# Rebuilding the prologue of a fused selective-scan and mixture-of-experts kernel: six chunks of batch 0 first, batch 1 prepared over six steps

**Profiler page.** How to read it: one execution, slowest core, us unless ns; L and a number is a source line. 1 busy time by engine, 2 the same in 40 slices (tenths; PEclk the granted TensorE clock), 3 DMA queues, 4 the chain that set the end, 5 groups by cost and what they waited for, 6 DMA issues and landing times.

```text
span 221.9 us, 3068 instructions
## 1 busy us (share of the span) xinstructions
PE 203.6 (92%) x1014; PEld 164.9 (74%) x1014; DVE 191.3 (86%) x277; ACT 91.5 (41%) x149; POOL 164.9 (74%) x116
## 2 busy tenths in 40 slices
PE   7695869698799899999999999999999999999992
PEld 3243546587688688888888888888888888888871
DVE  2899845899997999999999998999999999999963
ACT  2698317921533353443434343434343434343310
POOL 4249805968667799999999999998896969696520
PEclk9998599999999999999999999999999999999999
DMA  6919003120215447171725344544526164310005
GB/s 199 337 58 251 0 11 95 50 73 22 95 51 173 123 164 252 24 240 49 211 73 190 107 153 109 154 122 139 172 93 192 68 192 133 113 62 3 0 0 189
DMA packets 14589, 26.31 MB, mean 119 GB/s; under 512 B 1645, under 2 KB 4142, under 8 KB 14574
## 3 DMA queue, kind: packets, MB, share of 16 engines
q1 hardware_dynamic: 14302, 25.86, 38.0%
q10 hardware_dynamic: 272, 0.26, 0.3%
HBM read 24.93 MB, written 1.18 MB: 118 GB/s over the span
## 4 chain that ended last, share of the span: by engine, by line
PE 71%; DVE 14%; issue 5%; POOL 4%; DMA 3%; ACT 1%; POOLq 1%; DVEq 0%; SPq 0%
PE ps L732 35%; PE ps L760 22%; PE ps L769 11%; DVE ps L596 4%; PE ps L700 2%; POOL xn L321 2%; DMA xt<-x 1%; DMA w_r<-w 1%; POOL bx L309 1%; DVE hc L605 1%; DVE gate L579 1%; PE ps L691 1%; DVE stats L514 1%; DVE proj L551 1%; DVE rt L530 1%
## 5 line engine op out<-in xcount | busy, mean ns | idle before, releaser
L596 DVE TENSOR_TENSOR_SCAN ps<-ps,bx 128x512 f32<-128x512 f32 x64 | 78.3, 1223 | 1.0 <-POOL bx L309 1.0
L309 POOL TENSOR_TENSOR bx<-u,bb 128x1024 f32<-128x1024 f32 x31 | 74.4, 2400 | 0.0
L441 ACT ACTIVATE ps<-delta,A 128x512 f32<-128x512 f32 x64 | 44.1, 689 | 65.4 <-DVE hc L605 65.4
L760 PE MATMUL ps<-w_r,hid 128*128 128x256 f32 x272 | 64.6, 380 | 2.4 <-POOL hid L339 2.4
L339 POOL TENSOR_TENSOR hid<-ag,qs 128x512 f32<-128x512 f32 x34 | 44.1, 1296 | 27.5 <-DVE ag L620 27.2
L732 PE MATMUL ps<-xh,wg_h 128*128 128x512 f32 x136 | 60.5, 445 | 0.6 <-DVE qs L613 0.6
L760 PEld LDWEIGHTS ps<-w_r,hid 128*128 128x128 f32 x272 | 49.0, 190 | 9.1 <-issue 3.8
L732 PE MATMUL ps<-xh,wg_l 128*128 128x512 f32 x136 | 53.8, 396 | 0.0
L732 PE MATMUL ps<-xl,wg_h 128*128 128x512 f32 x136 | 53.5, 393 | 0.0
L605 DVE TENSOR_TENSOR hc<-ps,cc 128x512 f32<-128x512 f32 x64 | 44.2, 691 | 2.2
L452 ACT ACTIVATE th<-ps 128x512 f32<-128x512 f32 x34 | 20.3, 597 | 40.1 <-PE ps L732 40.1
(11 more groups left out here) (72 smaller groups left out, 110.6 us busy)
## 6 DMA issues: line engine op xcount, KB each, us to landing
bb<-rows SPq DMA_DIRECT2D x32, 256.0 KB, 3.9
cc<-rows SPq DMA_DIRECT2D x32, 256.0 KB, 3.7
w_r<-w SPq DMA_DIRECT2D x17, 384.0 KB, 3.1
out<-xt SPq DMA_DIRECT2D x4, 256.0 KB, 2.2
xt<-x SPq DMA_DIRECT2D x1, 512.0 KB, 5.5
xt<-x ACTq DMA_DIRECT2D x1, 256.0 KB, 3.6
xt<-x SPq DMA_DIRECT2D x1, 256.0 KB, 3.3
dsk<-dskip SPq DMA_DIRECT2D x1, 128.0 KB, 6.6
```

The costliest lines, as they stand in the source:

```text
L309: pool.tensor_tensor(bx[:, s % 2, :, :], u[:, :, tokens(b)], bs[:, None, :].to_broadcast([P, KC, L]), ALU.mult).then_inc(bx_ready, KC)
L441: act.activation(ps[:, DA + kc, :], delta[:, kc, tokens(b)], ACT.Exp, scale=A[:, kc * N + n:kc * N + n + 1]).then_inc(dA_ready, 1)
L596: dve.tensor_tensor_scan(ps[:, DA + kc, :], ps[:, DA + kc, :], bx[:, s % 2, kc, :], 0.0, ALU.mult, ALU.add).then_inc(scanned, 1)
L760: last = pe.matmul(acc(b)[:, j, :], hid[:, k % 2, j * P:(j + 1) * P], w_r[:, m % WS, 2 * KC * P:], start=first and j % 2 == 0, stop=True, ...
```

**Timings so far.**

| | before |
|---|---|
| median of 3 runs | 223.91 us (223.67 to 224.48) |
| the profiled execution, own time | 224.14 us |
| its span | 221.9 us |
| mean granted TensorE clock | 0.985 of full speed |
| busy: TensorE / VectorE / GpSimd / ScalarE | 203.6 / 191.3 / 164.9 / 91.5 us |
| up and gated products, three groups of 136 | 60.5 + 53.8 + 53.5 us |
| down products, 272 | 64.6 us |
| scans on VectorE, 64 | 78.3 us, 1223 ns each |

**Task.**

```python
def _L0_attn_ref(x, W_xproj, W_dt, b_dt, A_log, D):
    A = -jnp.exp(A_log)
    x_dbl = jnp.einsum('bld,kd->blk', x, W_xproj)
    ...
    delta = jax.nn.softplus(jnp.einsum('blr,dr->bld', delta, W_dt) + b_dt)
    deltaA = jnp.exp(delta[..., None] * A)
    BX = delta[..., None] * Bmat[:, :, None, :] * x[..., None]
    ...
    def step(h, inp):
        dA, bx, c = inp
        h = dA * h + bx
        y = jnp.einsum('bdn,bn->bd', h, c)
        return (h, y)
    ...
    y = jnp.moveaxis(ys, 0, 1) + D * x

def _L0_ffn_ref(hidden_states, Wr, Wg, Wu, Wd, Sg, Su, Sd, Wsg):
    ...
    probs = jax.nn.softmax(router_logits.astype(jnp.float32), axis=-1)
    routing_weights, selected = jax.lax.top_k(probs, K)          # K = 2 of E = 8
    C = jnp.einsum('tk,tke->te', routing_weights, jax.nn.one_hot(selected, E, dtype=x.dtype))
    expert_out = jax.vmap(lambda wg, wu, wd: _swiglu(x, wg, wu, wd))(Wg, Wu, Wd)
    moe_out = jnp.einsum('te,eth->th', C, expert_out)
    shared = jax.nn.sigmoid(x @ Wsg) * _swiglu(x, Sg, Su, Sd)

xn = _layernorm(x, axis=-1)
x = x + _L0_attn_ref(xn, ...) + _L0_ffn_ref(xn, ...)
```

**Patch.** The list FFN begins with six chunks of batch 0 and then six of batch 1, and the weight buffers grow from four slots to six. GpSimd no longer normalises batch 1; ScalarE does it, in two halves around its second tanh. TensorE makes the products of the first three pairs before it turns batch 1 (project, small transposes and rank products of batch 1 come in the loop at k = 4 and k = 5), and the first two down products come after the fourth pair. The projection of batch 1 has another bank, its routing is computed in k = 4 and 5 in place of 2 and 3, and its turned gates follow at k = 6. On VectorE the routing is cut into two functions, a few small operations take another form, and the sign of A moves to ScalarE.

```diff
@@ -36,10 +36,10 @@
 FIRST_B = 9
-WS = 4
...
-FFN = [(m, b) for b in range(NB) for m in range(4)] + [(m, b) for m in range(4, CHUNKS) for b in range(NB)]
+WS = 6
...
+FFN = [(m, b) for b in range(NB) for m in range(WS)] + [(m, b) for m in range(WS, CHUNKS) for b in range(NB)]
 NF = len(FFN)
@@ -145,7 +145,6 @@
         xn_act = sem("xn_act")
-        xn_pool = sem("xn_pool")
         xnT_ps = sem("xnT_ps")
@@ -191,7 +190,7 @@
         TURNED = (G, ACC + 2)
-        PROJ = (DA, ACC)
+        PROJ = (DA, ACC + 3)
         Z = (ACC, ACC + 2)
         def acc(b):
@@ -315,12 +314,6 @@
 
-            def normalise(b):
-                pool.wait_ge(nm_ready, b + 1)
-                for t in range(TB * b, TB * b + TB):
-                    pool.tensor_scalar(xn[:, t, :], xt[:, t, :], mv[:, t, 0:1], rs[:, t:t + 1],
-                                       ALU.subtract, ALU.mult).then_inc(xn_pool, 1)
...
             def weigh(k):
@@ -354,23 +347,21 @@
                 low_w(m)
-            normalise(1)
             drive_first()
             replicate(0)
-            weigh(0)
-            hidden(0)
             drive(1)
-            weigh(1)
-            hidden(1)
-            low_w(3)
+            for k in range(RAW):
+                weigh(k)
+                hidden(k)
+                low_w(3 + k)
             for k in range(RAW, NF):
...
                     drive(s + 1)
-                for m in range(4, CHUNKS):
+                for m in range(5, CHUNKS):
                     if first_k(m) - 2 == k:
                         low_w(m)
-                if k == 3:
+                if k == 6:
                     replicate(1)
@@ -387,9 +378,9 @@
 
-            def normalise():
-                act.wait_ge(nm_ready, 1)
-                for t in range(2, TB):
+            def normalise(lo, hi):
+                act.wait_ge(nm_ready, lo // TB + 1)
+                for t in range(lo, hi):
                     act.activation(xn[:, t, :], xt[:, t, :], ACT.Identity, bias=nm[:, t:t + 1], scale=rs[:, t:t + 1])\
@@ -453,7 +444,7 @@
             root(0)
-            normalise()
+            normalise(2, TB)
             high_w(0)
@@ -461,6 +452,8 @@
             act.activation(A[:, :], A[:, :], ACT.Exp).then_inc(A_exp, 1)
+            act.wait_ge(A_exp, 1)
+            act.activation(A[:, :], A[:, :], ACT.Copy, scale=-1.0).then_inc(A_ready, 1)
             high_w(1)
@@ -471,26 +464,30 @@
             tanh(0)
+            raw_up(1)
             decay(0, 1)
-            turned_x(1)
-            raw_up(1)
-            high_x(1)
+            normalise(TB, TB + 2)
             tanh(1)
+            normalise(TB + 2, NT)
+            high_w(3)
+            high_w(4)
             gates(0)
-            high_w(3)
             for k in range(RAW, NF):
...
                     decay(s + 1, 0)
-                for m in range(4, CHUNKS):
+                for m in range(5, CHUNKS):
                     if first_k(m) - 2 == k:
...
                 tanh(k)
-                if k == 4:
+                if k == 2:
+                    turned_x(1)
+                    high_x(1)
+                if k == 6:
                     gates(1)
...
                     decay(s + 1, 1)
-                if k == 2:
+                if k == 4:
                     router_exp(1)
@@ -527,8 +524,8 @@
                 link(dve.tensor_tensor(rt[:, t], rt[:, t], ve[:, t], ALU.mult))
-                link(dve.tensor_scalar(rt[:, t], rt[:, t], -0.5, 1.5, ALU.mult, ALU.add))
-                link(dve.tensor_tensor(rs[:, t], rs[:, t], rt[:, t], ALU.mult))
+                link(dve.scalar_tensor_tensor(rt[:, t], rt[:, t], -0.5, rs[:, t], ALU.mult, ALU.mult))
+                link(dve.scalar_tensor_tensor(rs[:, t], rs[:, t], 1.5, rt[:, t], ALU.mult, ALU.add))
                 dve.scalar_tensor_tensor(nm[:, t], mv[:, t, 0], -1.0, rs[:, t], ALU.mult, ALU.mult)\
@@ -564,25 +561,29 @@
                 small = ps[:, PROJ[b], :].rearrange("p (t c) -> p t c", t=TB)[:, :, ROW_G:ROW_B]
+                dve.tensor_scalar(lg[:, t, E], small[:, :, E], -1.0, 80.0, ALU.mult, ALU.min)
                 dve.tensor_copy(sm[:, t, :], small).then_inc(sm_copied, 1)
...
                 link(dve.tensor_reduce(rmx[:, t], sm[:, t, 0:E], AX.X, ALU.max))
-                dve.tensor_tensor(lg[:, t, 0:E], sm[:, t, 0:E], rmx[:, t, None].to_broadcast([P, TB, E]), ALU.subtract)
-                dve.tensor_scalar(lg[:, t, E], sm[:, t, E], -1.0, 80.0, ALU.mult, ALU.min).then_inc(lg_ready, 1)
...
-            def route(b):
+                dve.tensor_tensor(lg[:, t, 0:E], sm[:, t, 0:E], rmx[:, t, None].to_broadcast([P, TB, E]),
+                                  ALU.subtract).then_inc(lg_ready, 1)
...
+            def compare(b):
                 t = tiles(b)
...
                 dve.tensor_reduce(rsum[:, t, 0], eg[:, t, 0:E], AX.X, ALU.add)
-                link(dve.tensor_scalar(rsum[:, t, 1], eg[:, t, E], 1.0, None, ALU.add))
-                link(dve.reciprocal(rsum[:, t, :], rsum[:, t, :]))
-                dve.tensor_copy(gate[:, t, 0], rsum[:, t, 1])
+                link(dve.scalar_tensor_tensor(rsum[:, t, 1], eg[:, t, E], 1.0, eg[:, t, E], ALU.add, ALU.max))
+                link(dve.reciprocal(rsum[:, t, 0], rsum[:, t, 0]))
+                dve.reciprocal(gate[:, t, 0], rsum[:, t, 1])
                 link(dve.tensor_tensor(pr[:, t, :], eg[:, t, 0:E], rsum[:, t, 0:1].to_broadcast([P, TB, E]),
...
+            def choose(b):
+                t = tiles(b)
                 link(dve.tensor_tensor(ties[:, :, :, :], ties[:, :, :, :],
@@ -643,37 +644,37 @@
             roots(1)
-            dve.wait_ge(A_exp, 1)
-            dve.tensor_scalar(A[:, :], A[:, :], -1.0, None, ALU.mult).then_inc(A_ready, 1)
             logits(0)
...
                 make_u(0, kc)
-            route(0)
+            compare(0)
             silu(0)
-            turned_x(1)
+            choose(0)
+            silu(1)
             for k in range(RAW, NF):
...
                 weigh_h(s, 0)
-                if k == 2:
-                    silu(1)
-                    copy_proj(1)
                 scan(s, 1)
                 weigh_h(s, 1)
+                weigh_up(k)
+                silu(k)
                 if k == 2:
-                    logits(1)
+                    turned_x(1)
+                if k == 3:
                     for kc in range(KC):
                         low_x(1, kc)
-                if k == 3:
-                    route(1)
-                weigh_up(k)
-                silu(k)
-                if k == 3:
+                if k == 4:
+                    copy_proj(1)
+                    logits(1)
+                if k == 5:
+                    compare(1)
+                    choose(1)
                     for kc in range(KC):
                         make_delta(1, kc)
-                if k in (6, 7):
-                    make_u(1, k - 6)
+                if k in (8, 9):
+                    make_u(1, k - 8)
             for b in range(NB):
@@ -682,7 +683,7 @@
             def turn_x(b):
...
                     if b:
-                        pe.wait_ge(xn_pool, j + 1)
+                        pe.wait_ge(xn_act, j + 3)
                     elif j < 2:
@@ -694,7 +695,7 @@
             def project_x(b):
                 if b:
-                    pe.wait_ge(delta_ready, KC)
+                    pe.wait_ge(xl_ready, KC * NB)
                 for kc in range(KC):
@@ -703,8 +704,8 @@
             def full_rank(b, kc):
                 pe.wait_ge(proj_ready, b + 1)
-                if b:
-                    pe.wait_ge(xl_ready, KC * (b + 1))
+                if b and kc:
+                    pe.wait_ge(sm_copied, NB)
                 pe.matmul(ps[:, Z[b] + kc, :], wdt_s[:, kc, :], proj[0:R + 1, b, :], start=True, stop=True)\
@@ -717,8 +718,6 @@
             def turn_gates(b):
                 pe.wait_ge(delta_ready, KC * (b + 1))
-                if b == 0:
-                    pe.wait_ge(sm_copied, NB)
                 for k in range(2):
@@ -788,24 +787,27 @@
             gated(0)
+            up(1)
+            gated(1)
+            up(2)
+            gated(2)
             turn_x(1)
-            up(1)
-            project_x(1)
-            gated(1)
-            turn_small(1)
-            up(2)
             turn_gates(0)
-            gated(2)
-            for kc in range(KC):
-                full_rank(1, kc)
-            down(0)
-            turn_y(0)
-            down(1)
             for k in range(RAW + 1, NF):
...
                 gated(k)
-                if k == RAW + 2:
+                if k == RAW + 1:
+                    down(0)
+                    down(1)
+                    turn_y(0)
+                if k == 4:
+                    project_x(1)
+                if k == 5:
+                    turn_small(1)
+                    for kc in range(KC):
+                        full_rank(1, kc)
+                if k == 6:
                     turn_gates(1)
...
```

**Outcome.** The kernel now needs 5.5% more time.

The changed kernel takes 235.9 us (median; 235.75 to 237.54) against 223.9 us: a ratio of 1.055, 95% interval 1.050 to 1.060. It is 12.0 us slower. Its profiled span is 235.7 us in place of 221.9, and its mean granted clock 0.942 in place of 0.985. The profiled execution was the slowest of six (237.5 us; the others took 235.2 to 237.1), so its trace runs some 1.6 us over the median.

What follows compares the result with a forecast made beforehand. TensorE, gapless from 80 to 210 us, was taken to bound the kernel, so only earlier gaps count: 223.9 + 1.5 (step 5 later) + 0.9 (low clock) = 226.3 us, range 219.5 to 230.0.

Steps and rivals of the forecast that it cites:

- the sum to the end of scan step 5: Forecast total, compared where scan step 5's transposes finish (about 74.5 us before): 223.9 + 1.5 + 0.9 = 226.3 us.
- the end moves only with the waits before 80 us: TensorE is busy without a gap from 80 to 210 us, so only gaps before that move the end.
- GpSimd's first weighing starts at 28.7 us: Without normalisation on GpSimd and with gates turned earlier, its first weighing starts at 28.7 us in place of 35.62.
- the fourth pair (k = 3) at 32.6: On TensorE, the fourth pair's up product starts at 32.6 us in place of 45.05, 12.4 us earlier.
- a net gain of 4.7: TensorE: fourth pair 12.4 us earlier, against about 7.7 us of work moved behind that point; net about 4.7 us.
- the chain behind k = 5 opens about 9 us of TensorE waits: Batch 1's routing starts only after pairs k = 4 and 5; new TensorE gaps come to about 9 us against 3.
- some 5: VectorE idles some 5 us because batch 1's routing starts only after the pairs of k = 4 and 5.
- the low clock costs 1 to 2.5 us: TensorE gaps over 3 us may halve the clock: 1 to 2.5 us more in the likeliest case; sum takes 0.9.
- one slow stretch: The clock model: 20 to 30 us in the kernel before, where the granted clock averaged 0.66.
- step 5 would end near 76 us: On TensorE, the transposes of scan step 5 end near 76 us, 1.5 us later than before.
- the routing start at about 53.6 us: Batch 1's routing starts only after the pairs of k = 4 and 5, at about 53.6 us.
- The other side, 219.5 us if the chain hides: Rival: batch 1's chain hides behind TensorE's backlog, the net 4.7 us stays, time 219.5 us; chance of faster 0.3.

**Why the direction was right and the size wrong.**

In this section k numbers the pairs of chunk and batch, scan step k - 2 runs beside pair k, and "zeros" are matmuls of zeros put into TensorE's waits, which leave the result as it is.

The forecast was 226.3 us, 2.4 us slower; the kernel took 235.9, 12.0 us slower. The main cause of the loss is where batch 1's preparation now stands. It is a chain through all engines (projection, small transposes, logits, softplus with two table loads, tanh, routing, delta), and the change starts it behind the pairs of k = 4 and 5, where each link waits for one that its own engine's program order holds back. With only the order mended (projection at the end of k = 3, transposes and logits in k = 4, the comparison ahead of the tanh, the gates' spreading ahead of GpSimd's product, the row save later) and no other help, the kernel took 225.1 us: 10.8 of the 12.0 us came back. What stays of the change beside that order costs about 1 us. The forecast named this chain and priced its waits about rightly. The step that failed is the sum to the end of scan step 5, which ran almost everything at full clock from too early a start (4 and 5 below).

1. *That the end moves only with the waits before 80 us.* Right. From 100 to 200 us TensorE is busy 100.00 us of 100 in both kernels, and the transposes of scan step 5, the last ones that the waits delay, end 13.6 us later, as the span does (13.8).

2. *That GpSimd's first weighing starts at 28.7 us and the fourth pair (k = 3) at 32.6, 12.4 earlier, for a net gain of 4.7.* The mechanism was right, and its size too large: the weighing started at 31.87 and the fourth pair at 35.87, 3.3 later than forecast. The forecast names no low clock there; the second gated product waited 3.20 us, began at 23.80 and ran at 1.2 GHz until about 27. With zeros in TensorE's waits the fourth pair started at 34.44, so that the clock is about 1.4 of the 3.3; the cause of the rest stays open. The pair after it, k = 4, began 3.6 us earlier than before (47.77 against 51.37), and the moved products of batch 1 that were still to come are 4.3 us (1.88 + 0.53 + 1.90), so that the gain was gone before the chain began.

3. *That the chain behind k = 5 opens about 9 us of TensorE waits, against 3 before.* The links were right: VectorE waited 4.99 us for the transposes (forecast "some 5"), ScalarE took 6.7 us to the end of the next decay, the tanh came behind it, and TensorE waited 2.50 + 0.75 + 4.26 + 0.75 = 8.3 us. That the total came so near is partly luck, as slow matmuls filled time that would else have been waits: at full clock, with zeros, the waits and the zeros in them came to about 10.6 us. With batch 1's routing left out the kernel was 5.6 us faster, the same omission in the kernel before gave 1.2. With the small transposes alone earlier it took 233.0 us.

4. *That the low clock costs 1 to 2.5 us, of which the sum took 0.9.* This term failed. With zeros in the four waits and no wait removed, the changed kernel took 231.0 us, 4.9 less; in the mended order zeros in three waits were worth 3.9. The forecast took one slow stretch for a model; there are four, at about 24 to 27, 36 to 41, 62 to 68 and 76 to 85 us. From the k = 4 pair to the end of step 5's transposes the kernel takes 40.5 us in place of 23.3: 4.3 of the 17.2 more is moved work, about 6.3 is longer waits (8.3 against 2.0), and the 6.6 left is what the slower matmuls add up to by their rows (the down product behind step 3, for one, took 2.96 us in place of 1.54). With zeros that stretch still takes 36.6 us, so that 3.9 of the 6.6 can be had back there by the clock alone, by these two profiles.

5. *That step 5 would end near 76 us, 1.5 later.* This is the step that failed: it ended at 88.2, 13.6 later. About 3.3 of the 12.1 us missed are the late start, 2.4 the fourth pair's products at half clock (5.2 us in place of 2.8), and 6.6 the slower matmuls behind it. The chain began late with them: the forecast had the routing start at about 53.6 us, and VectorE's first operation on the logits ran at 58.38, the router's exponential at 60.55.

6. *What was not seen.* SyncE's save of batch 1's rows stands ahead of all row loads of the loop. With the projection moved to k = 4 it blocked them until 53 us, and GpSimd's product for step 3 waited 9 us. Moving the save later gave only 0.5 us in the changed kernel, within its spread, as the logits held the same scan, but 3.1 us once they were early. Nor was it seen that the order of six chunks costs by itself: 1.3 us, in the kernel before with that order alone.

7. *The other side, 219.5 us if the chain hides* (by the forecast's own terms, 223.9 less 4.7 is 219.2). It does not hide by itself. Put early, and with zeros in three waits, the changed kernel reaches 221.2 us, a ratio of 0.987 (0.985 to 0.990) to the kernel before. So the idea of the change was sound; its placement and the clock behind its waits cost it 14.7 us.

The single gains (0.5, 2.9, 4.9, 5.6 and 1.3) add up to more than 12.0; they are not shares of it, since what one edit mends another wait can hold.

**What to carry to other kernels.**

When a chain over several engines is moved to a later stage, list for each engine, DMA-issuing ones too, what stands behind the moved link in its program order: one early-placed wait blocks everything after it, and two such waits hide each other until one is mended. Put the links where their engines wait anyway, and spread a long block (a routing, a softplus) over steps rather than setting it between two scans. When TensorE must wait, count the half-clock stretch behind the wait as a second price, and see whether matmuls of zeros, added to a live accumulator, take it away.

**What the runs showed of the hardware.**

- The granted clock fell to 1.2 GHz behind TensorE's waits of 2.50, 3.20, 4.33 and 4.26 us in the changed kernel: 12 matmuls of the fourth pair took 5.2 us (35.87 to 41.03) there and 2.8 us (34.44 to 37.28) with zeros in the wait ahead of them. The full clock was worth 4.9 and 3.9 us in the two orders of the changed kernel, and 0.6 us in the kernel before, where one stretch of 0.66 was mended: a slow stretch is priced by what waits for it. The length of one wait does not tell where the clock falls: that stretch of the kernel before (20 to 30 us) has no wait of TensorE over 1.27 us, and behind one of 2.12 us, at 43.43, its clock stayed at 1.00.
- Some small VectorE operations that read only SBUF and ran beside a GpSimd product lasted until shortly after its end: a comparison of 128x256 took 2.54 us in place of 0.42 (69.96 to 72.50) beside a product of 2.38 us (69.83 to 72.21), a 128x32 product 2.01 in place of 0.18, a copy of 128x4 2.09 in place of 0.17. The operations that read PSUM (the weighing by C, 0.69 us each) did not change. Giving the copy another form moved the delay to the operation behind it and the time by nothing (ratio 1.000). The Trainium skill, in "SBUF — State Buffer", section "Who interferes with whom", says that a VectorE instruction with two SBUF inputs contends with a GpSimd instruction that reads SBUF, and that the shared ports are an exclusive lock. The comparison, whose two inputs lie in SBUF, agrees, with 2.54 us beside 2.38.
- Zeros added to an accumulator that is in use (16 before batch 1's gates, 3.63 us) took part in keeping the clock at 1.00 from 70 to 80 us, where the changed kernel had 0.75; they need no free PSUM bank.
